# Stores of residual patches issued from ScalarE's queue instead of SyncE's in a recurrent sweep

## The chip, the core and the metric

The kernel runs on one core of a Trainium2 chip. The metric is device time in microseconds of one execution, median of the runs. TensorE (PE), VectorE (DVE), ScalarE (ACT), GpSimd (POOL) and SyncE (SP) each run their own list of instructions and meet at semaphores. All sixteen DMA engines serve the core.

## What is computed

Four layers on x of shape (4, 48, 256, 256), each `x = x + layer(group_norm(x))`. Layer 0 is channel attention, layer 3 a gated feed-forward net with a filter on 8x8 patches. Layers 1 and 2, the ones that matter here, are four recurrent sweeps over the image (down, up, right, left), each step a convolution over 5 pixels of the line before:

```
def step(w, b):
    def f(carry, inp):
        nxt = inp + _conv1d(carry, w, b)
        return (nxt, nxt)
    return f
...
l0 = R[Ww - 1]
_, l_rest = jax.lax.scan(step(left_w, left_b), l0, R[Ww - 2::-1])
...
x = x + _L2_conv_ref(_gn(x), ...)
x = x + _L3_conv_ref(_gn(x), ...)
```

The result of layer 2 is needed twice: as input of layer 3, and as the residual that layer 3 adds at its very end, there in the order of 8x8 patches.

## The kernel before

`build` (L2062) calls `right_left_phase` once for layer 1 and once for layer 2. The phase has a way there (256 columns to the right) and a way back (255 steps to the left). Only in layer 2 does it get the tensor `patches`; then the way back also writes the result a second time, reordered. "The second left way" below is this way back in layer 2.

The way back goes in blocks of 16 columns. Step r of block m is t = 255 + 16m + r. In one step:

- PE adds the convolution of the last line (nine 96x96 by 96x256 matmuls for each of two half lines, L276) onto a PSUM line that ACT has filled with the stored line of the way there.
- DVE splits the sum into a rounded part and a rest (`split`, L341 and L343), which the next step's matmuls read. It also takes statistics of the result tile (`measure`, L139).
- ACT runs, in this order, `fill` (L640, the PSUM line two steps ahead), `keep_state` (L647, PSUM line to `state`) and one `repack` (L658). `repack` copies a sixteenth of the finished tile of the block before into a patch buffer `px`; four of them make one part (a quarter of a tile), and each of the two `px` buffers holds one part. The repacking of block m-1 begins at step 4 of block m (REPACK_FROM = 4), so parts 0, 1, 2 are done with steps 7, 11 and 15 of block m and part 3 with step 3 of block m+1.
- POOL adds the kept line to the residual in a result tile (`place`, L733). There are three result tiles in turn.

The first repack of a part waits until the part before last, which used the same `px` buffer, has been stored (`px_stored`). ACT does nothing else meanwhile, and `fill` and `keep_state` of the next steps are behind it.

SP issues all transfers of the phase, in an order written out by hand (L599 to L617). For a block m it is:

- the tile store of block m-1 (`store_back`, L572, 3 MB, after the last `place`),
- part 3 of block m-2 (`store_patches`, L581),
- the residual load for block m+1 (`load_residual`, L558, 3 MB, after `measured` and after the store of the tile whose place it takes),
- parts 0 and 1 of block m-1,
- the line reload (`load_back`, L567, 3 MB of lines of the way there, after `fill` has read the buffer out, which is at step 13),
- part 2 of block m-1.

One part is two DMAs of 48 x 8 x 256 floats (two times 384 KB, rows of 1 KB). Tile stores, residual loads and line reloads are pairs of DMAs of 64 and of 32 rows of 8192 floats (32 KB each row).

After the last step ACT still has 20 repacks to do, and the phase ends when the last part has landed.

Of the kernel before, what the change touches and what calls it, by code (L numbers as in the profile page):

```python
# [24 lines left out]
B, C, H, W = 4, 48, 256, 256  # L25
C2 = 2 * C
BLK = 16
NB = H // BLK
# [81 lines left out]
def col_parts(name, t, wb, tile):  # L110


    if name in BY_COLUMN:
        block = t[wb].rearrange("h c k q s -> (h c) (k q s)")
        return [(block[part], tile[part]) for part in (UPPER, LOWER)]
    v = tile.rearrange("p (k q s) -> p k q s", q=2, s=B * SUB)
    if name in TURNED:
        return [(t[:, wb, wp].rearrange("hb hp c b s -> (hp c) hb (b s)")[part], v[part, :, wp])
                for wp in range(2) for part in (UPPER, LOWER)]
    return [(t[:, wb, hp, wp].rearrange("hb c b s -> c hb (b s)"), v[hp * C:(hp + 1) * C, :, wp])  # L120
            for hp in range(2) for wp in range(2)]
# [397 lines left out]
PX_PARTS = 4  # L519
# [4 lines left out]
def right_left_phase(nc, names, src, taps_right, taps_left, right, dst, residual, stats, patches=None):  # L524
# [4 lines left out]
    WHOLE_IN, BACK_OUT = (32 if n in BY_COLUMN else 64 for n in names)  # L529
    with Phase(nc, "rl") as ph:  # L530
# [4 lines left out]
        px = [ph.sb(f"px{k}", [C2, 64 // PX_PARTS, 128]) for k in range(2)] if patches is not None else None  # L535
# [5 lines left out]
        back_out = [ph.sem(f"back_out{k}") for k in range(3)]  # L541
        placed, measured = ph.sem("placed"), ph.sem("measured")
        px_made = ph.sem("px_made")
        px_stored = [ph.sem(f"px_stored{k}") for k in range(2)]
        block = ph.block()

        @block.sync
        def _(sp):
            def load(n, k):
                for d, s in col_parts("up", src, n, wide[k][:, :]):  # L550
                    sp.dma_start(s, d).then_inc(loaded[k], 16)

            def store(n, k):
                sp.dma_start(right[:, bass.ds(BLK * n, BLK)], lines[k][:, :, :, :]).then_inc(stored[k], 16)

            def load_residual(m):
                for d, s in col_parts(names[0], residual, NB - 1 - m, results[m % 3][:, :]):
                    sp.dma_start(s, d).then_inc(whole[m % 3], 16)  # L558

            def load_back(m):  # L560

                k = 1 - m % 2
                sp.wait_ge(ch.filled, BLK * m + BLK - 1)
                if m == 0:
                    sp.wait_ge(placed, 1)
                for part in (UPPER, LOWER):
                    sp.dma_start(lines[k][part], right[part, BLK * (LAST - 1 - m):BLK * (LAST - m)]).then_inc(back_in[k], 16)  # L567

            def store_back(m):
                sp.wait_ge(placed, BLK * m + BLK)  # L570
                for d, s in col_parts(names[1], dst, NB - 1 - m, results[m % 3][:, :]):
                    sp.dma_start(d, s).then_inc(back_out[m % 3], 16)  # L572

            def store_patches(m, q):
                if patches is None:
                    return
                sp.wait_ge(px_made, PX_PARTS * m + q + 1)
                n = NB - 1 - m
                for hp in range(2):
                    rows = patches[:, n % 2, hp, 8 * q:8 * q + 8, n // 2].rearrange("c x q n -> c x (q n)")  # L580
                    sp.dma_start(rows, px[q % 2][hp * C:(hp + 1) * C, :, :].rearrange("p (j q) n -> p j (q n)", q=2)).then_inc(px_stored[q % 2], 16)  # L581

            load(0, 0)
            load(1, 1)
            load_residual(0)
            with sp.Fori(0, LAST // 2) as i:
                for k in range(2):
                    ch.hold_stepped(sp, BLK * (2 * i + k) + BLK)
                    load(2 * i + k + 2, k)
                    store(2 * i + k, k)  # L590
            for c in range(CHAINS):
                sp.wait_ge(ch.stepped[c], BLK * (NB - 1))
            load_residual(1)
            for k in range(2):
                sp.wait_ge(stored[k], 16 * (LAST // 2))
            for c in range(CHAINS):
                sp.wait_ge(ch.stepped[c], BLK * NB)
            load_residual(2)
            for m in range(NB):  # L599
                if m >= 1:  # L600
                    store_back(m - 1)
                if m >= 2:
                    store_patches(m - 2, 3)
                    if m + 1 < NB:
                        sp.wait_ge(measured, m - 1)
                        sp.wait_ge(back_out[(m - 2) % 3], BACK_OUT * ((m - 2) // 3 + 1))
                        load_residual(m + 1)
                if m >= 1:
                    store_patches(m - 1, 0)
                    store_patches(m - 1, 1)  # L610
                if m < LAST:
                    load_back(m)
                if m >= 1:
                    store_patches(m - 1, 2)
            store_back(NB - 1)
            store_patches(NB - 2, 3)
            for q in range(PX_PARTS):  # L617
                store_patches(NB - 1, q)
            for k in range(3):
                sp.wait_ge(back_out[k], BACK_OUT * len(range(k, NB, 3)))  # L620
            if patches is not None:
                for k in range(2):
                    sp.wait_ge(px_stored[k], 16 * 2 * 2 * NB)

        @block.scalar
        def _(act):
            def fill(t):

                n, at = (STEPS - 1 - t) // BLK, (STEPS - 1 - t) % BLK
                if t - DEPTH < H:  # L630
                    for c in range(CHAINS):
                        act.wait_ge(ch.stepped[c], t - DEPTH + 1)
                else:
                    act.wait_ge(ch.copied, t - DEPTH - TURN)
                if n >= LAST:
                    for c in range(CHAINS):
                        act.wait_ge(ch.stepped[c], STEPS - t)
                elif at == BLK - 1:
                    act.wait_ge(back_in[n % 2], 32 * ((LAST - 1 - n) // 2 + 1))
                nc.scalar.copy(ch.line(t), lines[n % 2][:, at].rearrange("p b n -> p (b n)")).then_inc(ch.filled, 1)  # L640

            def keep_state(t):
                for c in range(CHAINS):
                    act.wait_ge(ch.rest[c], t + 1)
                if t - TURN > DEPTH:
                    act.wait_ge(placed, t - TURN - DEPTH + 1)
                nc.scalar.copy(state[:, t % DEPTH].rearrange("p b n -> p (b n)"), ch.line(t)).then_inc(ch.copied, 1)  # L647

            def repack(m, n):

                q, w, e = n // 4, n // 2 % 2, n % 2
                if n == 0:
                    act.wait_ge(placed, BLK * m + BLK)
                if n % 4 == 0 and PX_PARTS * m + q >= 2:
                    act.wait_ge(px_stored[q % 2], 32 * ((PX_PARTS * m + q) // 2))
                v = results[m % 3][:, :].rearrange("p (k q b e i j) -> p k q b e i j", k=NB, q=2, b=B, e=2, i=HALF // 2)
                o = px[q % 2][:, :, :].rearrange("p (j q) (b k e) -> p q b e k j", q=2, b=B, e=2)
                ins_ = nc.scalar.copy(o[:, w, :, e], v[:, :, w, :, e, q].rearrange("p k b j -> p b k j"))  # L658
                if n % 4 == 3:
                    ins_.then_inc(px_made, 1)  # L660

            fill(H)
            fill(H + 1)
            for t in range(H, STEPS):
                if t + 2 < STEPS:
                    fill(t + 2)
                keep_state(t)
                n = t - TURN - BLK - REPACK_FROM
                if patches is not None and n >= 0:
                    repack(n // BLK, n % BLK)  # L670
            if patches is not None:
                for n in range(BLK * NB - BLK - REPACK_FROM, BLK * NB):
                    repack(n // BLK, n % BLK)

        @block.tensor
        def _(pe):
# [1546 lines left out]
```

## Time and profile before

| | us |
|---|---|
| median of 3 runs | 9957.96 |
| lowest and highest run | 9957.05, 9973.75 |
| profiled execution, its own time | 9970.61 |
| span of the profiled execution | 9968.8 |
| PE busy | 9312.1 (93%) |
| DVE busy | 7567.0 (76%) |
| POOL busy | 4818.1 (48%) |
| ACT busy | 3297.2 (33%) |
| DMA, queue q1 (SP's) | 1718.10 MB, 69.1% of 16 engines |

Shares of busy time are means over all stages. PE is busy nearly throughout; in the slices between 6400 and 7100 us its digit falls to 8 and then 5 and the granted clock is below full in some stretches. In that stretch the DMA digit is at 8 to 9. All transfers of data are on one queue, q1; two others (q8, q14) carry instructions.

### The profile page before, as it was taken

How to read it: one execution, taken by the hardware profiler on the slowest of the kernel's cores; microseconds unless marked ns; L12 is line 12 of the kernel's file. 1: busy time of each engine (PE TensorE's matmuls, PEld its weight loads, DVE VectorE, ACT ScalarE, POOL GpSimd, SP SyncE). 2: the span in 40 equal slices, each digit the busy share in tenths (PEclk: the TensorE clock that was granted, in tenths of full speed). 3: DMA queues.
4: the chain of work that ended last, by engine and by line, in shares of the span. 5: the costliest groups of instructions: out<-in, count | busy, mean ns of one | idle time of the engine just before them, and what ended most of it. 6: DMA issues, size and time to landing. Idle time of an engine off the chain costs nothing. (4 is left out here: it accounts for less than half of the span.)

```text
span 9968.8 us, 201048 instructions
## 1 busy us (share of the span) xinstructions
PE 9312.1 (93%) x67960; PEld 8648.4 (87%) x67960; DVE 7567.0 (76%) x17507; ACT 3297.2 (33%) x3571; POOL 4818.1 (48%) x4443
## 2 busy tenths in 40 slices
PE   5999789997999899997999989988599999999989
PEld 5999756667999899997999989988599999999954
DVE  7778256556888688997888868878698888889954
ACT  2332145542235400343225510277433333333300
POOL 3555134334555455775555545656355454545500
PEclk9999699998999999998999999999799999999999
DMA  6553068777855555676875555599688888888879
GB/s 195 172 172 118 13 167 201 196 187 137 177 139 178 168 173 179 206 266 154 178 150 161 178 161 177 168 286 296 154 129 133 130 134 127 134 126 136 131 267 367
DMA packets 1283866, 1725.21 MB, mean 173 GB/s; under 512 B 834106, under 2 KB 1179520, under 8 KB 1208960
## 3 DMA queue, kind: packets, MB, share of 16 engines
q1 hardware_dynamic: 1283296, 1718.10, 69.1%
q8 instruction: 299, 4.90, 0.2%
q14 instruction: 271, 2.22, 0.1%
HBM read 845.92 MB, written 578.81 MB: 143 GB/s over the span
## 5 line engine op out<-in xcount | busy, mean ns | idle before, releaser
L276 PE MATMUL du_sum<-du_high,sw_down_high 96*96 96x256 f32 x6132 | 1080.4, 285 | 69.2 <-DVE du_high L323 42.2
L276 PE MATMUL du_sum<-du_low,sw_down_high 96*96 96x256 f32 x6132 | 1114.5, 290 | 0.2
L276 PE MATMUL du_sum<-du_high,sw_down_low 96*96 96x256 f32 x6132 | 1072.9, 283 | 1.0 <-issue 1.0
L733 POOL TENSOR_TENSOR rl_wide<-rl_wide,rl_state 96x512 f32<-96x512 f32 x510 | 843.9, 1655 | 384.3 <-ACT rl_state L647 384.3
L1816 PE MATMUL gf_four<-gf_full_high,l_w_hid_full_high 128*128 128x256 f32 x3072 | 884.4, 288 | 51.5 <-DMA gf_left<-gf_full_high 46.1
L971 POOL TENSOR_TENSOR gf_full_low<-gf_sums,gf_full_high 96x2080 fp32r<-96x2080 f32 x128 | 596.0, 4656 | 613.4 <-DVE gf_hid_a L1900 608.4
L276 PEld LDWEIGHTS du_sum<-du_high,sw_down_high 96*96 96x96 f32 x6132 | 824.5, 163 | 77.3 <-DVE du_high L323 44.1
L334 POOL TENSOR_TENSOR du_low<-du_lines,du_high 96x128 fp32r<-96x128 f32 (+1 forms) x1024 | 617.1, 603 | 563.2 <-DVE du_lines L324 563.2
L334 POOL TENSOR_TENSOR rl_low<-rl_lines,rl_high 96x128 fp32r<-96x128 f32 (+1 forms) x1024 | 616.8, 602 | 535.9 <-DVE rl_lines L324 535.9
L1816 PE MATMUL gf_four<-gf_full_low,l_w_hid_full_high 128*128 128x256 f32 x3072 | 869.8, 283 | 4.6 <-DMA gf_left<-gf_full_low 4.6
L1816 PE MATMUL gf_four<-gf_full_high,l_w_hid_full_low 128*128 128x256 f32 x3072 | 873.3, 284 | 0.0
L1816 PE MATMUL gf_four<-gf_left,l_w_hid_left_twice 128*128 128x256 f32 x3072 | 871.2, 284 | 0.0
L1816 PE MATMUL gf_four<-gf_left,l_w_hid_left_low 128*128 128x256 f32 x3072 | 869.8, 283 | 0.0
L334 POOL TENSOR_TENSOR du_low<-du_state,du_high 96x128 fp32r<-96x128 f32 x1020 | 615.4, 603 | 518.6 <-DVE du_state L324 518.6
L965 POOL TENSOR_TENSOR gf_sums<-gf_block 96x520 f32<-96x520 f32 x512 | 602.7, 1207 | 525.7 <-DVE gf_hid_a L1900 517.9
L276 PEld LDWEIGHTS du_sum<-du_high,sw_down_low 96*96 96x96 f32 x6132 | 827.7, 163 | 1.1 <-issue 1.1
L276 PEld LDWEIGHTS du_sum<-du_low,sw_down_high 96*96 96x96 f32 x6132 | 792.4, 163 | 37.1 <-issue 1.1
L439 ACT COPY du_wide<-du_state 96x512 f32<-96x512 f32 x510 | 624.0, 1224 | 508.8 <-DVE du_state L324 508.8
L1282 POOL TENSOR_TENSOR co_low<-co_raw,co_high 128x2880 fp32r<-128x2880 f32 x64 | 510.7, 7979 | 526.7 <-ACT co_high L1274 526.7
L640 ACT COPY rl_sum<-rl_lines 96x512 f32<-96x512 f32 x510 | 326.6, 641 | 1198.7 <-DVE rl_lines L324 1198.7
L1300 PE MATMUL co_x_rest<-co_high,co_pair 128*96 128x432 f32 x2048 | 709.4, 360 | 0.0
L971 POOL TENSOR_TENSOR va_full_low<-va_block,va_full_high 96x1300 fp32r<-96x1300 f32 x128 | 384.7, 3021 | 565.9 <-ACT va_full_high L921 565.9
(230 smaller groups left out, 25450.3 us busy)
## 6 DMA issues: line engine op xcount, KB each, us to landing
co_raw<-in_x_chunks SPq DMA_DIRECT2D x64, 1728.0 KB, 7.0
du_wide<-x SPq DMA_DIRECT2D x64, 1536.0 KB, 20.8
up<-du_wide SPq DMA_DIRECT2D x128, 768.0 KB, 12.3
down<-du_lines SPq DMA_DIRECT2D x28, 3072.0 KB, 27.4
right<-rl_lines SPq DMA_DIRECT2D x28, 3072.0 KB, 17.2
rl_wide<-up SPq DMA_DIRECT2D x64, 1024.0 KB, 10.5
rl_wide<-x SPq DMA_DIRECT2D x32, 2048.0 KB, 16.2
x<-rl_wide SPq DMA_DIRECT2D x32, 2048.0 KB, 10.8
```

What stands on the lines that cost most here:

```text
L276: mm = self.nc.tensor.matmul(self.half_line(r, c), w[0:kk, k, :], x[0:kk, (r - 1) % RING, 2 * c:2 * c + 2, k:k + PAIRS], start=(n == 0 and ...
L334: self.nc.gpsimd.tensor_tensor(self.low_of(r, 2 * c, nb), state[:, 0:nb], self.high_of(r, 2 * c, nb), ALU.subtract)\
L439: nc.scalar.copy(result(k, r), by_sub_block(state[:, (TURN + r) % DEPTH])).then_inc(placed, 1)
L640: nc.scalar.copy(ch.line(t), lines[n % 2][:, at].rearrange("p b n -> p (b n)")).then_inc(ch.filled, 1)
L733: nc.gpsimd.tensor_tensor(at, at, by_sub_block(row), ALU.add).then_inc(placed, 1)
L965: last = g.tensor_tensor(self.sums4[:, 4 * t:4 * t + 4, :], d[x], d[y], op)
L971: g.tensor_tensor(self.full["low"][u % self.slots][0:C2, :, :], rows, self.full["high"][u % self.slots][0:C2, :, :], ALU.subtract).then_in ...
L1282: nc.gpsimd.tensor_tensor(low[n % SPLITS][:, :, :], raw[n % RAW_TILES][:, 1:NR, :], high[n % SPLITS][:, 1:NR, :], ALU.subtract)\
L1300: nc.tensor.matmul(s[0:C2, 0:REACH * (hi - lo)], w, high[:, y:y + REACH, lo:hi], start=begin and at == a, stop=end and at == a + 1)
L1816: mm = nc.tensor.matmul(four[tile][t // 2][:, (t % 2) * HN:(t % 2 + 1) * HN], w[0:k, t, 128 * tile:128 * tile + 128], px[0:k, 4 * t + 2 * ...
```

## The change

`store_patches` moves from SP's list to ACT's. ACT now issues the two stores of a part directly ahead of the first repack of the next part (steps 8, 12, 0 and 4 of the blocks), after `fill` and `keep_state` of that step, and the last part after the last repack. The waits stay: `px_made` ahead of a store, `px_stored` ahead of a buffer's next use. On SP a wait on `px_made` is added ahead of the residual load, which had been implied by the store of part 3 that stood in front of it. The final wait for all patch stores moves to ACT too.

```
--- before.py
+++ after.py
             for m in range(NB):
                 if m >= 1:
                     store_back(m - 1)
-                if m >= 2:
-                    store_patches(m - 2, 3)
-                    if m + 1 < NB:
-                        sp.wait_ge(measured, m - 1)
-                        sp.wait_ge(back_out[(m - 2) % 3], BACK_OUT * ((m - 2) // 3 + 1))
-                        load_residual(m + 1)
-                if m >= 1:
-                    store_patches(m - 1, 0)
-                    store_patches(m - 1, 1)
+                if m >= 2 and m + 1 < NB:
+                    sp.wait_ge(measured, m - 1)
+                    if patches is not None:
+                        sp.wait_ge(px_made, PX_PARTS * (m - 1))
+                    sp.wait_ge(back_out[(m - 2) % 3], BACK_OUT * ((m - 2) // 3 + 1))
+                    load_residual(m + 1)
                 if m < LAST:
                     load_back(m)
-                if m >= 1:
-                    store_patches(m - 1, 2)
             store_back(NB - 1)
-            store_patches(NB - 2, 3)
-            for q in range(PX_PARTS):
-                store_patches(NB - 1, q)
...
+            def store_patches(m, q):
+                act.wait_ge(px_made, PX_PARTS * m + q + 1)
+                n = NB - 1 - m
+                for hp in range(2):
+                    rows = patches[:, n % 2, hp, 8 * q:8 * q + 8, n // 2].rearrange("c x q n -> c x (q n)")
+                    act.dma_start(rows, px[q % 2][hp * C:(hp + 1) * C, :, :].rearrange("p (j q) n -> p j (q n)", q=2)).then_inc(px_stored[q % 2], 16)
+
             fill(H)
             fill(H + 1)
             for t in range(H, STEPS):
...
                 n = t - TURN - BLK - REPACK_FROM
                 if patches is not None and n >= 0:
+                    if n and n % 4 == 0:
+                        store_patches((n - 1) // BLK, (n - 1) % BLK // 4)
                     repack(n // BLK, n % BLK)
             if patches is not None:
                 for n in range(BLK * NB - BLK - REPACK_FROM, BLK * NB):
+                    if n % 4 == 0:
+                        store_patches((n - 1) // BLK, (n - 1) % BLK // 4)
                     repack(n // BLK, n % BLK)
+                store_patches(NB - 1, PX_PARTS - 1)
+                for k in range(2):
+                    act.wait_ge(px_stored[k], 16 * 2 * 2 * NB)
```

SP's list in the middle of the second left way, before: a write to `lines` is a line reload, one to `x3` a tile store, one from `x2` a residual load, and each two to `patches` are one part, here parts 2 and 3 of one tile.

```order
L567 DMA rl39257_lines0<-right 64x8192
L567 DMA rl39257_lines0<-right 32x8192
L581 DMA patches<-rl39257_px0 48x8x256 x2
L572 DMA x3<-rl39257_wide1 64x8192
L572 DMA x3<-rl39257_wide1 32x8192
L581 DMA patches<-rl39257_px1 48x8x256 x2
L558 DMA rl39257_wide0<-x2 64x8192
L558 DMA rl39257_wide0<-x2 32x8192
```

The same place on SP with the change:

```order
L567 DMA rl39257_lines0<-right 64x8192
L567 DMA rl39257_lines0<-right 32x8192
L572 DMA x3<-rl39257_wide1 64x8192
L572 DMA x3<-rl39257_wide1 32x8192
L558 DMA rl39257_wide0<-x2 64x8192
L558 DMA rl39257_wide0<-x2 32x8192
```

The parts are gone from between the three big transfers, whose order among each other is as it was.

ACT's list with the change, from the last repack of a part to the first of the next (L620 is `fill`, L627 `keep_state`, L638 `repack`; in the list before, these are L640, L647 and L658, with no DMA among them):

```order
L638 COPY rl39257_px0<-rl39257_wide1 96x64x8
L620 COPY rl39257_sum1<-rl39257_lines0 96x512
L627 COPY rl39257_state<-rl39257_sum3 96x512
L647 DMA patches<-rl39257_px0 48x8x256 x2
L638 COPY rl39257_px1<-rl39257_wide1 96x64x8
```

Two DMA issues now stand between `keep_state` and `repack` in every fourth step.

## Rows read from the trace of the kernel before

**Rows 1.** Source view, `keep_state` (L647): left way of layer 1, then of layer 2.

```profile
L647 ACT COPY rl_state<-rl_sum x255: 582/584/587, 4042.5 to 4597.8; 96x512 f32<-96x512 f32 x128
...
L647 ACT COPY rl_state<-rl_sum x255: 572/584/629, 6401.8 to 7070.0; 96x512 f32<-96x512 f32 x128
```

**Rows 2.** Waits in the second left way: who waited for whom, us, times, longest.

```profile
ACT rl_px L658 <- DMA patches<-rl_px: 115.9, 31, 11.3
...
PE rl_sum L276 <- ACT rl_sum L640: 74.9, 26, 8.1
```

**Rows 3.** Timeline of ACT around one such wait (start us, us).

```profile
6631.03 1.14 ACT L658 COPY rl_px<-rl_wide 96x512 f32<-96x512 f32 x1
...
6635.12 1.20 ACT L658 COPY rl_px<-rl_wide 96x512 f32<-96x512 f32 x1
...
6641.83 1.06 ACT L658 COPY rl_px<-rl_wide 96x512 f32<-96x512 f32 x1 [4.51 <-DMA patches<-rl_px]
```

**Rows 4.** Timeline of SP's issues over the same block.

```profile
6601.48 1.14 SPq L567 DMA_DIRECT2D rl_lines<-right  x2
6608.39 0.83 SPq L581 DMA_DIRECT2D patches<-rl_px  x2
6609.26 2.94 SPq L572 DMA_DIRECT2D x<-rl_wide  x2
6618.02 1.38 SPq L581 DMA_DIRECT2D patches<-rl_px  x2
6619.49 4.68 SPq L558 DMA_DIRECT2D rl_wide<-x  x2
6626.75 10.46 SPq L581 DMA_DIRECT2D patches<-rl_px  x4
6643.41 1.14 SPq L567 DMA_DIRECT2D rl_lines<-right  x2
```

**Rows 5.** Windows of that block, one transfer each; last columns PEclk, DMA share, GB/s.

```profile
6602.00:6612.00 10.00, 10.00 (x64) 10.00 (x63) 6.20 (x15) 7.79 (x12) 6.32 (x4) 0.72 1.03 315
6612.30:6615.50 3.20, 3.20 (x29) 3.20 (x28) 3.10 (x9) 3.15 (x5) 2.36 (x2) 1.00 0.85 293
6615.50:6622.50 7.00, 7.00 (x60) 7.00 (x59) 6.76 (x17) 6.85 (x11) 5.40 (x4) 1.00 1.05 423
6622.50:6626.50 4.00, 4.00 (x36) 4.00 (x35) 3.90 (x10) 3.89 (x6) 2.96 (x3) 1.00 0.82 193
6626.50:6637.00 10.50, 10.40 (x87) 10.17 (x86) 9.98 (x24) 9.32 (x15) 7.61 (x5) 1.00 1.07 305
6637.00:6643.50 6.50, 2.71 (x23) 2.47 (x21) 4.08 (x10) 1.99 (x4) 1.67 (x2) 0.86 0.72 242
```

**Rows 6.** DMA view of two of these windows, 6602 to 6612 and 6637 to 6643.5.

```profile
DMA packets 112, 3.15 MB, mean 315 GB/s; under 512 B 16, under 2 KB 16, under 8 KB 16
...
DMA packets 1579, 1.57 MB, mean 242 GB/s; under 512 B 76, under 2 KB 1578, under 8 KB 1578
```

**Rows 7.** Source view of L581: all issues, then one part alone on the queue (7104 to 7106).

```profile
L581 SPq DMA_DIRECT2D patches<-rl_px x128: 315/408/2662, 6451.5 to 7104.9; - x128
...
DMA to landing us min/median/max: 3.9/8.9/22.1
...
DMA to landing us min/median/max: 3.9/4.4/4.8
```

**Rows 8.** Windows of the two left ways: most of layer 1's, most of layer 2's.

```profile
4061.00:4543.00 482.00, 482.00 (x3970) 482.00 (x3969) 462.80 (x1093) 236.22 (x440) 365.85 (x221) 1.00 0.78 263
6460.00:7040.00 580.00, 504.99 (x3848) 498.75 (x3847) 458.52 (x1069) 449.59 (x643) 352.64 (x214) 0.92 0.90 285
```

**Rows 9.** Timeline of ACT after the last step of the second left way.

```profile
7076.92 3.73 ACT L658 COPY rl_px<-rl_wide 96x512 f32<-96x512 f32 x4 [1.75 <-DMA patches<-rl_px]
7091.94 7.18 ACT L658 COPY rl_px<-rl_wide 96x512 f32<-96x512 f32 x8 [11.28 <-DMA patches<-rl_px]
7100.82 3.69 ACT L658 COPY rl_px<-rl_wide 96x512 f32<-96x512 f32 x4 [1.71 <-DMA patches<-rl_px]
```

More of the change, by code:

```diff
@@ L572, in store_back @@
                     sp.dma_start(d, s).then_inc(back_out[m % 3], 16)
[L574 to L581, printed above, removed]
             load(0, 0)
@@ L601, in _ @@
                     store_back(m - 1)
-                if m >= 2:
-                    store_patches(m - 2, 3)
-                    if m + 1 < NB:
-                        sp.wait_ge(measured, m - 1)
-                        sp.wait_ge(back_out[(m - 2) % 3], BACK_OUT * ((m - 2) // 3 + 1))
-                        load_residual(m + 1)
-                if m >= 1:
-                    store_patches(m - 1, 0)
-                    store_patches(m - 1, 1)
+                if m >= 2 and m + 1 < NB:
[4 more added lines that the diff above has]
+                    load_residual(m + 1)
                 if m < LAST:
                     load_back(m)
-                if m >= 1:
-                    store_patches(m - 1, 2)
             store_back(NB - 1)
-            store_patches(NB - 2, 3)
-            for q in range(PX_PARTS):
-                store_patches(NB - 1, q)
             for k in range(3):
                 sp.wait_ge(back_out[k], BACK_OUT * len(range(k, NB, 3)))
-            if patches is not None:
-                for k in range(2):
-                    sp.wait_ge(px_stored[k], 16 * 2 * 2 * NB)
         @block.scalar
```

## Prediction, made before the changed kernel ran

> **What bounds the stage now.** I compared first the two left ways, which differ in the patches alone [rows 1]. Layer 1's 255 steps go from 4042.5 to 4597.8, 555.3 us, or 555.3 / 254 = 2.19 us a step. Layer 2's go from 6401.8 to 7070.0, 668.2 us. So 112.9 us are lost in layer 2, and nothing outside this way is touched by the change.
>
> Then the waits [rows 2]: ACT waits 115.9 us in 31 pieces before `repack` for patches to be stored, and PE waits 74.9 us for ACT's `fill`. Three of ACT's waits lie behind the last step, 1.75 + 11.28 + 1.71 = 14.7 us [rows 9]; 28 waits with 101.2 us lie in the way. The loss is 112.9 / 101.2 = 1.12 times these, since PE's granted clock is also below full for a while after a stall: 0.72 in the first ten us of the block in rows 5, 1.00 later on.
>
> Why does ACT wait? SP's issues [rows 4] beside the windows [rows 5, 6] show one queue that is emptied in order. The line reload moves its 96 pieces of 32 KB in 10.0 us, part 2 takes 3.2, the tile store 7.0, part 3 4.0, the residual load 10.5, and parts 0 and 1 together 6.5 (1536 pieces of 1 KB). That is 41.2 us of a block that lasts 42 (reload to reload, 6601.5 to 6643.4). Part 0 was issued at 6626.75 just behind the residual load, which left the queue at 6637; ACT's `repack` at step 12, which needs part 0's buffer, waited 4.51 us until 6641.8 [rows 3]. Alone on the queue a part lands 3.9 and 4.8 us after its two issues [rows 7], 5.2 from the first issue, while four steps give it 4 x 2.19 = 8.8. So the transfer in front is what makes ACT wait, but the queue has little air: the DMA share is 0.90 over most of layer 2's way against 0.78 in layer 1's [rows 8].
>
> **The change, part by part.**
>
> *128 issues leave SP and come to ACT.* Median 408 ns each [rows 7], 52 us in all. On SP they were waited for by nobody but the transfers behind them. On ACT eight issues add 3.3 us to a block. ACT's own cycle when it catches up is (6635.12 - 6631.03) / 2 = 2.04 us [rows 3], so 16 steps leave 16 x (2.19 - 2.04) = 2.4 us of cover. At worst 0.9 us a block, 14 us over 15 blocks; I take 0, since half of an issue lies under `keep_state` of 0.58 us that still runs. If ACT's queue is backed up, an issue can last 2.66 us, as the longest on SP did [rows 7], 2.25 more, and `fill` and `keep_state` are queued behind it.
>
> *SP's added wait* on `px_made` stands where part 3's store waited for the same repack: 0. The final wait on ACT replaces SP's: 0.
>
> *The big transfers no longer have parts in front of them.* The residual load can follow the tile store at once, some 4 us sooner. Its user is POOL's next block, so by itself this earns nothing.
>
> *The parts no longer stand behind a big transfer in one queue; they share the engines with it.* This carries the sum, and no row shows two data queues at once. While the big transfers run, the DMA share is 1.03 to 1.07 [rows 5]: an engine works on about one piece at a time, so a part's pieces get between the big ones, not beside them. Big pieces cost 16 x 10.0 x 1.03 / 96 = 1.72 us of an engine, small ones 16 x 6.5 x 0.72 / 1536 = 0.05 us. An engine has 6 big pieces of a transfer and 48 small ones of a part. The two ends: the engine changes queue after every piece, and a part gets one small piece for each big one; or it shares by time, and a part is through in about twice its 3.2 us. I take the first end, because every row has whole pieces following each other on an engine and none shows a piece being cut or held for another.
>
> With it I walk through a block; 0 is ACT's `repack` at step 12. Part 1 is issued there; the line reload starts pushing at 3 (6643.4 to 6644.6 against 6641.8), when part 1 is nearly through; I allow 2 us of wait at step 16, so that is at 8.8 + 2 = 10.8. Part 2 is issued there. The reload runs until 13 and the tile store from 13 to 20. Step 19's `repack` is at 10.8 + 6.6 = 17.4 and done by 19, so the residual load follows without a gap, 20 to 30.5. In these 20 us some 2 + 6 + 6 = 14 big pieces pass and part 2 has got 14 of its 48. The other 34 need 34 / 48 x 3.2 = 2.3 us and about one us to land: 34. Step 20, at 10.8 + 8.8 = 19.6, needs that buffer: **ACT waits some 14 to 15 us**. PE stops two steps later, having used up its filled lines. Part 3, behind part 2, is there by 37.5, before step 24 at 43. Part 0 of the next tile finds the queue empty. So 2 + 15 = 17 us of wait a block, in the 13 blocks (m = 2 to 14) that have all three transfers: 221 us, times 1.12, 247 us, in place of 112.9: **+134 us**.
>
> *The end.* After the last step the tile store stood in front of parts 3 and 0 and cost the wait of 11.28 us [rows 9]. With two queues, part 3 still waits out the store (7 us), then ACT has 16 repacks of 0.93 and two short waits: -7 us, between -11 and 0.
>
> **Sum**: +134 - 7 + 0 = +127 on the profiled execution's 9970.6, 10098; the median of the runs shown is 12.6 below that execution, so **10085 us**. If part 2 gets through sooner, so that ACT waits 9 us a block instead of 17, it is 13 x 9 x 1.12 = 131 against 112.9 and -7: +11, about 9970; with two issues a block held for 2.25 us more, 58 us on top: 10143. Own range of this forecast: 9985 to 10150.
>
> **The rivals.**
>
> *Faster: the parts get through beside the big transfers.* If a turn of the small queue holds a dozen pieces or more, or time is shared, part 2 needs 4 turns: 4 x 1.72 + 2.4 = 9.3 us from issue, against 8.8 at hand and a little slack in ACT. ACT's waits all but vanish. For it: 5.2 us alone is well inside four steps. Against it: the engines then have to carry 0.90 x 580 us of work in less time; filled to 0.97 the 580 become 538 [rows 8], -42 us, with the end about -47; if transfers overlap better than that, up to -113 - 7. It gives **9913 us**, 9838 to 9945. It decides at about ten small pieces to a turn.
> The Trainium skill ("DMA: Bandwidth & Descriptors", section "Queues, rings and completion order") states that an engine goes round the queues and drains a whole packet, typically 9 to 17 descriptors, from one before it switches. No row here shows two such queues. By this rule, with patch pieces as the descriptors, the sum would be this rival's, 9913 instead of 10085.
>
> *No difference: the wait only changes its place.* With some four small pieces to a turn, part 2 needs 12 turns and is through at about 27 in the walk above, a wait of 8.5 us a block in place of 7.2 (101.2 / 14). 13 x 8.5 x 1.12 = 124 against 112.9 and -7: **9962 us**. The same comes out if the full queue alone sets the block, 41.2 of 42 us, whoever issues.
> The Trainium skill (same page, "Issuing engines are not separate DMA queues") says that issuing from several engines saves only the issue time, as all share the same 16 engines. SP's issue time bounds nothing here, so by that the median would stay at 9958.
>
> *The change does not act.* ACT's list has the DMAs where the diff says, so I give this nothing.
>
> **How the numbers follow.** The forecast has 0.53, all of it slower by over 0.2% (20 us, about what a measurement of this kernel can tell from no change). The faster rival has 0.33, all faster. The unchanged one has 0.14, of which 0.01 slower. So faster 0.33, same 0.13, slower 0.54. The range goes from 9890, which takes in the upper half of the faster rival, to 10150: it leaves out some 0.12 below and 0.05 above.
>
> **What would show it.** Right: 13 waits of ACT before L658 of some 15 us, at the first repack of a tile (step 20 of the walk), each ended by patch stores; landings of part 2 over 20 us after issue while a tile store and a residual load run; the second left way at about 800 us; the mean DMA share down towards 0.75. The step on ACT's issues is right if they stay near 0.4 us and none precedes a PE wait. Wrong: landings of all parts under 9 us, ACT's waits under 20 us in sum and a way of some 625 us mean the faster rival; waits of 100 us at other steps and a way of 665 us the unchanged one. A wait of POOL for the residual or of `fill` for reloaded lines would be a mechanism that I have not counted.

## The result and the profile after

The changed kernel takes 10221.95 us (median of 4 runs, 10201.08 to 10230.97), the kernel before on the same chip 9965.85: ratio 1.0254, 95% interval 1.024 to 1.0268, so 256 us slower. The profiled execution took 10230.0 us, 259 more than that of before.

The page's table of DMA queues shows that the change acts; q10 is ACT's new queue (packets, MB, share of 16 engines):

```profile
q1 hardware_dynamic: 1232096, 1667.76, 65.8%
q10 hardware_dynamic: 51200, 50.34, 1.8%
```

The time is lost in the second left way alone. The source view of `keep_state` (now L627) from 6370 us on:

```profile
L627 ACT COPY rl_state<-rl_sum x255: 571/583/627, 6382.7 to 7316.5; 96x512 f32<-96x512 f32 x128
```

The way takes 7316.5 - 6382.7 = 933.8 us, where it took 668.2 [rows 1]: +265.6. The phases ahead of it were 19.1 us shorter (6382.7 against 6401.8), those behind it some 11 longer; the change touches neither, and in the profiles of the runs below the way begins anywhere between 6374.6 and 6402.3. The waits from 6390 to 7500 us, who for whom, total, times, longest (compare [rows 2]):

```profile
ACT rl_px L638 <- DMA patches<-rl_px: 372.7, 17, 29.0
PE rl_sum L276 <- ACT rl_sum L620: 343.6, 15, 27.9
...
ACT rl_px L638 <- issue: 15.8, 42, 1.7
```

The same view for the way alone has 14 of ACT's waits, 358.4 us:

```profile
ACT rl_px L638 <- DMA patches<-rl_px: 358.4, 14, 29.0
```

One wait a block, then, 25.6 us on average, in place of 28 short ones. PE's 15 waits for `fill` are the same stops seen one engine on. The timeline of ACT (start us, us) shows where it waits in one block; the repack at 6757.60 is step 12, the prediction's 0:

```profile
6738.00 1.07 ACT L638 COPY rl_px<-rl_wide 96x512 f32<-96x512 f32 x1 [27.76 <-DMA patches<-rl_px]
...
6756.71 0.85 ACTq L647 DMA_DIRECT2D patches<-rl_px  x2
6757.60 1.17 ACT L638 COPY rl_px<-rl_wide 96x512 f32<-96x512 f32 x1 [0.33 <-issue]
...
6765.45 0.87 ACTq L647 DMA_DIRECT2D patches<-rl_px  x2
6766.36 1.18 ACT L638 COPY rl_px<-rl_wide 96x512 f32<-96x512 f32 x1 [0.35 <-issue]
...
6774.20 1.48 ACTq L647 DMA_DIRECT2D patches<-rl_px  x2
6803.23 1.07 ACT L638 COPY rl_px<-rl_wide 96x512 f32<-96x512 f32 x1 [28.47 <-DMA patches<-rl_px]
```

Part 2 is issued at 6765.45, part 3 at 6774.20; the next repack needs part 2's buffer and comes at 6803.23, 65.2 us after the one at 6738.00. A block before took 42 us. SP's issues in that block, without parts in front of them (compare [rows 4]):

```profile
6759.28 1.35 SPq L567 DMA_DIRECT2D rl_lines<-right  x2
6765.64 1.15 SPq L572 DMA_DIRECT2D x<-rl_wide  x2
6773.78 1.14 SPq L558 DMA_DIRECT2D rl_wide<-x  x2
```

The source view gives the time from issue to landing of these transfers; first the reload of 6759.28, then part 2, then the residual load of 6773.78:

```profile
DMA to landing us min/median/max: 14.2/15.7/17.2
...
DMA to landing us min/median/max: 31.7/34.5/37.3
...
DMA to landing us min/median/max: 19.5/23.5/27.6
```

Maximum: the second DMA of each. The reload is there at 6759.84 + 17.2 = 6777.0, the residual at 6774.34 + 27.6 = 6801.9, and part 2 at 6765.81 + 37.3 = 6803.1, just before ACT goes on. Alone a part landed in 4.8 [rows 7]. What the engines did in between, in the DMA view of five stretches (6765.5 to 6771.5, 6765.5 to 6774, 6774 to 6788, 6788 to 6796, 6796 to 6803):

```profile
q1 hardware_dynamic: 58, 1.44, 116.2%
...
q1 hardware_dynamic: 83, 1.90, 99.4%
q10 hardware_dynamic: 59, 0.06, 3.2%
...
DMA packets 378, 4.95 MB, mean 354 GB/s; under 512 B 44, under 2 KB 232, under 8 KB 232
...
q1 hardware_dynamic: 189, 4.75, 97.5%
q10 hardware_dynamic: 188, 0.19, 4.3%
...
q1 hardware_dynamic: 58, 1.31, 73.5%
q10 hardware_dynamic: 500, 0.49, 20.4%
...
GB/s 70 76 88 111 135 141 181 217 217 222 211 222 222 222 234 234 392 170 170 170 170 158 135 293 59 47 23 23 23 23 18 23 23 29 23 23 23 23 23 23
...
q10 hardware_dynamic: 809, 0.79, 32.7%
q1 hardware_dynamic: 11, 0.07, 2.4%
```

In the first 6 us after its issue part 2 moves nothing: q10 has no row. From 6774 to 6788 the two queues move 189 and 188 pieces, one for one, and by bytes 25 to 1. (44 of them are under 512 B. They are q1's, since q10's 0.19 MB are 188 times 1 KB; so some 145 pieces of 32 KB stand against the 188.) Only after 6788 do the parts get through, and in the last 2.5 us of the stretch to 6803 the rate is 23 GB/s, where it was 211 to 234 from 6797.2 to 6798.8: a tenth, as if few of the sixteen engines still had pieces of the parts. So part 2 is held through reload, tile store and residual load, and then by the last engines.

### The profile page after: what moved, and what is told of

Same layout as the page of the kernel before. It is cut to its first block and busy times, and to the rows that moved or that the text cites. A ratio compares the mean times of both kernels' runs of the same rounds, so it can differ in the third digit from the quotient of the medians.

```text
span 10228.2 us, 201049 instructions
## 1 busy us (share of the span) xinstructions
PE 9320.4 (91%) x67960; PEld 8665.6 (85%) x67960; DVE 7556.3 (74%) x17507; ACT 3294.1 (32%) x3571; POOL 4809.4 (47%) x4443
## 5 line engine op out<-in xcount | busy, mean ns | idle before, releaser
L276 PE MATMUL rl_sum<-rl_high,sw_left_high 96*96 96x256 f32 x3060 | 550.6, 289 | 343.6 <-ACT rl_sum L620 343.6
L276 PEld LDWEIGHTS rl_sum<-rl_high,sw_left_high 96*96 96x96 f32 x3060 | 423.7, 167 | 347.3 <-issue 340.8
L620 ACT COPY rl_sum<-rl_lines 96x512 f32<-96x512 f32 x510 | 327.4, 642 | 1197.9 <-DVE rl_lines L324 1197.9
```

The source lines that it names most:

```text
L276: mm = self.nc.tensor.matmul(self.half_line(r, c), w[0:kk, k, :], x[0:kk, (r - 1) % RING, 2 * c:2 * c + 2, k:k + PAIRS], start=(n == 0 and ...
```

## The experiments

The theory after the result was the prediction's: a part's pieces take turns with the big ones, so its time hangs on the number of turns (theory A of the first runs). The rivals stand in each expectation. The ratio is always to the kernel before, run beside it (medians 9965.9 to 9974.1); "over before" is the difference to that.

**Cutting the big pieces.** Changed kernel; the big transfers of layer 2 in pieces of 4 KB instead of 32.

```
+            def cut(v):
+                if patches is None:
+                    return [v]
+                v = v.rearrange("p (y x s) -> p x y s", x=2, y=4)
+                return [v[:, 0], v[:, 1]]
...
-                    sp.dma_start(d, s).then_inc(back_out[m % 3], 16)
+                    for to, of in zip(cut(d), cut(s)):
+                        sp.dma_start(to, of).then_inc(back_out[m % 3], 16)
...
```

> The changed kernel, but the tile stores, residual loads and line reloads of layer 2 (second left way included) go in pieces of 4 KB instead of 32 KB; the bytes and the order of SP's queue are the same, only each pair of DMAs becomes four. Theory A (an engine takes one piece from each queue in turn, whatever their sizes): a part's 48 pieces per engine then need 48 turns of some 0.2 us, so part 2 lands 10 to 14 us after its issue instead of 37.6; ACT's waits before the repack fall from 372.7 us to under 80; time 9900 to 9990. Theory B (the loss comes from ACT issuing the stores, or from the three big transfers that follow each other without a gap, whatever the pieces): waits stay over 300 us, time 10180 to 10260.

Measured: 10102.6 us, ratio 1.0139 (1.0122 to 1.0156), 136 over before. ACT's waits fell, but to 210.2 us, not under 80. Both theories' numbers missed: A's for a rescue, B's for none. The turns themselves held: from 6710 to 6722 q1 and q10 moved 878 and 875 pieces. But part 2 of that block landed 18.0 us after its issue, sooner than the 37.3 above and later than the 10 to 14 of theory A. Shorter turns help; they don't free the parts.

**Larger pieces of the parts.** Changed kernel; `patches` laid out so that a row of a part is one piece of 8 KB.

```
...
-    patches = nc.dram_tensor("patches", [C, 2, 2, 32, W // 32, 2, B * H // 8], F32).ap()
+    patches = nc.dram_tensor("patches", [C, W // 32, 2, 2, 32, 2, B * H // 8], F32).ap()
```

> The changed kernel, but the patches lie in another order in HBM, so that a part is written in pieces of 8 KB (3 per engine and DMA) and not of 1 KB; the last phase reads them in pieces of 1 KB in turn, so that the result is the same. Theory A: part 2 needs 6 turns per engine instead of 48, some 6 x 1.7 us, and lands 11 to 16 us after its issue; ACT's waits fall from 372.7 us to 40 to 120; time 9930 to 10010, of which up to 30 us may be the slower reading in the last phase. Theory B: waits stay over 300 us, time 10180 to 10280.

Measured: 10123.92 us, ratio 1.0154 (1.0137 to 1.0171), 157 over before; waits 230.3 us in 29 pieces where 40 to 120 were expected. Each DMA of a part now has three pieces for an engine instead of 24, and still lands late: part 2 of one block 18.2 us after its issue, while q1 and q10 moved 134 and 138 pieces (6738.5 to 6750), one for one again. So again part of the loss is gone and part is left. Some 11 of the 157 us are the last phase's: its first and last `fi_scaled` lie 385.7 us apart, 374.9 in the kernel before.

**An eighth of the parts.** Changed kernel; each store writes one row of eight, so seven eighths of the patch copy are left out, and the last phase reads its residual from another tensor.

```
-                    rows = patches[:, n % 2, hp, 8 * q:8 * q + 8, n // 2].rearrange("c x q n -> c x (q n)")
+                    rows = patches[:, n % 2, hp, 8 * q:8 * q + 1, n // 2].rearrange("c x q n -> c x (q n)")
...
```

> The changed kernel, but each store of patches writes only an eighth of its rows (48 pieces of 1 KB per DMA, 3 per engine), and the last phase reads its residual from another tensor of the same size (so the added residual is not the right one). All 128 issues on ACT, all waits and the order on SP stay. Theory A: the issues on ACT cost next to nothing; part 2 needs 6 turns at most; ACT's waits are under 40 us and the second left way takes 560 to 600 us (layer 1's takes 555.3); the big transfers land as in layer 1 (reload 13.3, tile store 12.5, residual 19.7 us for the second DMA of each); time 9840 to 9900. Theory B, issues on ACT hold up the recurrence: way over 640 us, time over 9940.

Measured: 9949.54 us, ratio 0.9984 (0.9974 to 0.9994). The source view of the stores: part 1's two issues at 6709 with the queues nearly empty, then part 2's at 6727 beside reload and tile store:

```profile
DMA to landing us min/median/max: 2.5/2.6/2.6
...
DMA to landing us min/median/max: 11.0/12.8/14.6
```

Six pieces for an engine per part, and still 14.6 us from issue to landing. ACT waits 92.5 us in the way, 25 times, though few bytes are stored. The time and the way (7062.4 - 6402.3 = 660.1 us) are within B's numbers, but not for B's reason: the waits for ACT's own issues are 11.7 us in all. From 6727.4 to 6732.4, the 5 us behind part 2's issue, q1 moves 51 pieces and q10 none. So beside the big transfers even a tiny part is late, by a late start and its few turns. The other seven eighths of the pieces are what turns that into 256 us.

**The order without the second queue.** Kernel before, everything on SP, but in the order that the transfers take in the changed kernel: store, residual, then parts 2, 3, 0, 1, then reload.

```
+                if m >= 2 and m + 1 < NB:
...
+                    load_residual(m + 1)
                 if m >= 2:
+                    store_patches(m - 2, 2)
                     store_patches(m - 2, 3)
...
-                if m >= 1:
-                    store_patches(m - 1, 2)
```

> One queue with the order that the change makes: SP issues all transfers as in the kernel before, but parts 2 and 3 stand behind the residual load instead of around the tile store, as they are served with the change; ACT issues nothing. Theory A (the change loses by the order, and beyond that by the two queues sharing the engines, which lengthens the three big transfers): here the big transfers land as in layer 1, the residual load some 33 us after the reload's issue instead of 42.6, part 2 some 4 us later, ACT waits about 20 us a block at step 20 instead of 28; time 10090 to 10160. Theory B (the order alone makes the whole loss, the second queue costs nothing more): waits of 26 to 30 us, time 10190 to 10260.

Measured: 10197.12 us, ratio 1.0233 (1.0218 to 1.0249), 229.5 over before. In the way ACT waits 14 times, 330.1 us, at the same step:

```profile
ACT rl_px L660 <- DMA patches<-rl_px: 330.1, 14, 26.8
...
6797.34 1.07 ACT L660 COPY rl_px<-rl_wide 96x512 f32<-96x512 f32 x1 [24.18 <-DMA patches<-rl_px]
```

The time is in theory B's range; the waits, 330.1 / 14 = 23.6 us a block, lie between the two theories'. Nothing is shared between queues here, and 229.5 us are lost, nearly the 256: the parts come behind a reload, a store and a residual load that follow each other without a gap. So such an order is enough for a loss of this size. It doesn't show that the turns cost nothing: here the order was written by hand, with the change it comes about by the one-for-one turns, and the two runs that changed the pieces alone gave back 120 and 99 us.

**Putting the order back on two queues, step by step.** Changed kernel; SP waits for parts to land before it issues: the residual load for part 2 (first line below), the reload for part 1 (second), both.

```
+                        sp.wait_ge(px_stored[0], 32 * (2 * (m - 2) + 2))
...
+                        sp.wait_ge(px_stored[1], 32 * (2 * (m - 1) + 1))
                     load_back(m)
```

> The changed kernel with one more wait on SP: the residual load is issued only when part 2 of the tile two blocks back has been stored. Theory A: the small queue finds the engines free after the tile store, part 2 lands 4 to 6 us after that, so the wait of 28 us at step 20 becomes 13 to 17; part 3 is then caught beside the residual load and ACT waits another 3 to 9 us at step 24; time 10080 to 10190. Theory B: a later residual load can only lengthen the block: time 10210 to 10330.

> The changed kernel with one more wait on SP: the line reload is issued only when part 1 of the tile under repacking has been stored (some 3.5 us later than with the change). If the reload is lengthened (17.1 us to landing against 13.3 in layer 1) because part 1 is still on the engines when it begins, it lands 13 to 14 us after its issue here and at the same moment as with the change, and the time is within 30 us of the changed kernel's 10222. If it is lengthened by part 2 and the tile store that come while it runs, it still needs 16 to 18 us, everything behind it is 3.5 us later and the time is 10240 to 10290.

> The changed kernel in which SP issues the residual load only after part 2 of the tile before has landed, and the line reload only after part 1 has landed: the two holds that were run apart (10135.56 and 10173.8 us against 10221.95) in one kernel. Theory A (each hold takes its own stretch of the wait away): the gains add, 48 + 86 = 134 us, so 10070 to 10110, longest wait of ACT under 17 us. Theory B (both stand for the same thing, the transfers that follow each other without a gap while part 2 is due; a hold only shifts the queue): 10125 to 10180, as with one of them. In both the kernel before stays ahead.

Measured: residual held 10135.56 us, ratio 1.0174 (1.0157 to 1.0191), 169 over before, longest wait 17.6 us; the time is theory A's, but the second wait a block did not come (14 waits in the way). Reload held 10173.8, ratio 1.0207 (1.0191 to 1.0223), 206 over; here the reload lands at most 14.0 us after issue, where the changed kernel's took 17.2 in the block above:

```profile
L567 SPq DMA_DIRECT2D rl_lines<-right x26: 515/549/584, 6463.0 to 7169.1; - x26
...
DMA to landing us min/median/max: 8.5/12.1/14.0
```

Its expectation held for the landing and missed by 18 us for the time: holding back the reload, which starts beside the tail of part 1 in the changed kernel, gained 48 us. Both held: 10097.87, ratio 1.0136 (1.0121 to 1.0152), 131 over, as theory A there said: the gains of 86 and 48 add up (134 expected of 10221.95, 124 measured), so the two holds remove different pieces of the wait.

Then the whole order of before on two queues: the tile store waits for part 2, the residual load for part 3, the reload for part 1.

```
+                    if patches is not None and m >= 2:
+                        sp.wait_ge(px_stored[0], 32 * (2 * (m - 2) + 2))
                     store_back(m - 1)
...
+                        sp.wait_ge(px_stored[1], 32 * (2 * (m - 2) + 2))
...
+                        sp.wait_ge(px_stored[1], 32 * (2 * (m - 1) + 1))
                     load_back(m)
```

> The changed kernel, stores of the patches still on ACT's queue, with three waits on SP that give the transfers the order of the kernel before: the tile store only after part 2 of the tile before has landed, the residual load only after part 3, the line reload only after part 1. Theory A (the order is what costs, not the second queue): ACT's longest wait under 9 us, its waits 90 to 160 us in sum, and 9970 to 10040 us, above the kernel before by the one or two us from the end of a transfer to its landing and the next start, three times a block. Theory B (the second queue costs by itself): above 10070 us, close to the 10097.87 us of the two holds.

Measured: 10057.79 us, ratio 1.0085 (1.0071 to 1.0099), 84 over before; between the two theories' numbers. ACT's waits for landed parts are below those of before now (82.6 against 115.9 us [rows 2]), but another wait has grown. The waits of this kernel and its ACT timeline:

```profile
ACT rl_px L643 <- issue: 109.3, 42, 6.1
ACT rl_px L643 <- DMA patches<-rl_px: 82.6, 18, 12.4
...
6727.15 6.24 ACTq L652 DMA_DIRECT2D patches<-rl_px  x2
6733.49 1.07 ACT L643 COPY rl_px<-rl_wide 96x512 f32<-96x512 f32 x1 [5.78 <-issue]
...
6758.01 0.85 ACTq L652 DMA_DIRECT2D patches<-rl_px  x2
```

The two issues of a part last 6.24 us while the tile store (issued at 6720.12) runs, and 0.85 us with no big transfer under way; `fill` and `keep_state` are queued behind them. So the second queue has a price of its own here, an issue that holds ACT: both waits together are 191.9 us, 76 more than before, close to the 84. In the changed kernel the waits for issues were 15.8 us in all, and so with the reload held; with the residual load held they were 49.4, with both holds 47.6. Why ACT's issues last longer in this arrangement than in that one stays open.

**Larger pieces, order of before, one queue.** Kernel before with the parts in pieces of 8 KB: once as 64 + 32 rows with both halves in one DMA, the last phase reading with four DMAs per channel; once with the layout of the second run.

```
-                for hp in range(2):
...
+                rows = patches[n // 2, n % 2].rearrange("h c x q n -> (h c) (x q n)")
+                for part in (UPPER, LOWER):
+                    sp.dma_start(rows[part, 2048 * q:2048 * q + 2048], px[q % 2][part].rearrange("p j n -> p (j n)")).then_inc(px_stored[q % 2], 16)
...
```

> The kernel before (one queue, its order), but the patches lie in another order in HBM, so that a part is stored as 64 and 32 rows of 8 KB, six rows per engine, instead of twice 48 rows cut in 1 KB; the last phase reads them in four DMAs per channel, in pieces of 1 KB. If the full queue sets the block (41.2 of 42 us), each part that takes 2.5 us instead of 3.2 to 4.0 takes some 3 to 5 us off a block: ACT's waits before the repack fall from 115.9 us to under 70, time 9900 to 9950. If the block is set by the wait behind the residual load alone, waits stay over 95 us and the time is 9945 to 9985.

> The kernel before, all transfers on SP's queue in its order, with the patches tensor laid out so that a row of a part is one piece of 8 KB instead of eight of 1 KB; each part is still two DMAs of 48 rows, and the last phase reads pieces of 1 KB in one DMA per channel. Theory A (the stage's gain of 39 us in the run with 64 + 32 rows came from the larger pieces): the same gain without the dearer reads, ACT's waits 80 to 95 us, 9920 to 9945 us. Theory B (it came from dividing a part into 64 + 32 rows that go to all sixteen engines alike): ACT's waits stay at 105 to 120 us and the time within 15 us of the kernel before.

Measured: the first 10028.38 us, ratio 1.0068 (1.0054 to 1.0081), a miss of both ranges, as are ACT's waits, 86.1 us. Its second left way is shorter, 7035.5 - 6387.4 = 648.1 us against 668.2, but the last phase, which reads the new layout, grew: the first and last `fi_scaled` lie 9974.2 - 9517.3 = 456.9 us apart, where it was 9931.0 - 9556.1 = 374.9 before. (Of the 39 us that the next expectation calls the stage's gain, 14.4 are an earlier start, 6387.4 against 6401.8; way and end together gained some 25.) The second 9961.74, ratio 0.9997 (0.9988 to 1.0006): no difference. B's time came, A's did not; ACT's waits, 101.2 us, lie between the two. The way was 11.8 us shorter (7048.4 - 6392.0 = 656.4), the last phase 6 us longer (381.0 between first and last `fi_scaled`). No run that does the whole work beats the kernel before.

## Why the prediction was right in its direction and wrong in its size

*Right.* Slower, in the second left way alone. One wait a block at step 20 of the walk, in front of the first repack of a tile, ended by patch stores: 13 such waits were forecast, 14 are there. Parts 0 and 1 find a free queue (part 1 of the block above landed within 5.4 us). By 6788 part 2 had moved 15.4 of its 48 pieces an engine (59 up to 6774 and 188 more, 247 / 16), where the walk gave 14 for the gapless stretch. That the counts agree is in part luck: the walk takes turns from the issue on, while no piece moved for 6 us and then 59 against 25 of q1 up to 6774. ACT's issues near 0.4 us, as the source view says (minimum, median, maximum in ns):

```profile
L647 ACTq DMA_DIRECT2D patches<-rl_px x128: 322/446/5457, 6433.0 to 7353.1; - x128
```

The longest, 5.5 us, lay under a wait for a part. The waits of `rl_px` for issues are 15.8 us in sum, just above the 14 us of the upper bound; I took 0. SP's added wait on `px_made` lasts (waits of SP):

```profile
SPq L597 <- ACT rl_px L638: 89.9, 13, 7.2
```

In the block above it ends at 6773.8, while the tile store issued before it runs until 6787.5, so the 0 holds there.

*Wrong: the term "ACT waits some 14 to 15 us".* The forecast was 2 + 15 = 17 us a block, 221 us in sum and 247 us of way. Measured were 358.4 us in sum, and 933.8 - 555.3 = 378.5 us of way above layer 1's, so 1.06 per us of wait instead of 1.12. With 112.9 taken off that is +265.6 where +134 stood. Against the walk, 0 at 6757.60:

- Step 20 came at 6774.76 (6803.23 - 28.47), 17.2 instead of 19.6. The 2 us that I allowed before step 16 did not occur, and ACT had caught up. 2.4 us more wait.
- The big transfers ran gapless until about 6796, 38.4 instead of 30.5. I had taken 10.0, 7.0 and 10.5 us from the windows of [rows 5], where the transfers don't meet the parts' pieces. That is 8 us more. Some 3.4 of it may be the reload's start in the tail of part 1 (holding it back gained 48 us in 14 blocks).
- "The other 34 need 34 / 48 x 3.2 = 2.3 us and about one us to land": from 6796 to 6803.1 it was 7 us instead of 3.3. I counted with sixteen engines that finish together; the rate of 23 GB/s at the end speaks for their finishing apart.

2.4 + 8 + 3.7 = 14 us; 14.4 forecast at step 20 plus 14 is the 28.5 measured there. The windows have another trap: they count a piece where it begins, so a transfer lands some us after its window closes (the residual load's window of [rows 5] ends at 6637.0, and in the walk I let the next begin at once).

*Wrong: the end, "-7".* The stretch is 7368.0 - 7316.5 = 51.5 us from the last step to the norm's last small matmul, 49.5 before: the wait behind the last tile store is 12.50 us in place of 11.28 [rows 9]. 2 us lost, not 7 gained.

*Too narrow: the cause.* The prediction had the big transfers close up in its walk, but let the turns between two queues carry the sum. The run on one queue shows that standing behind these transfers costs 229.5 us without any turns. The runs with other pieces show that the turns set how far behind a part falls: part 2 landed in 18.0 and 18.2 us instead of 37.3, and 120 and 99 us of the 256 came back. How the 256 us divide between the two is not shown. In the kernel before, parts stood between the big transfers and each got through in its turn.

*The rivals.* The faster one needed about ten small pieces to a turn; in this trace 188 pieces of q10 stand against 189 of q1 in 14 us. The Trainium skill ("DMA: Bandwidth & Descriptors", section "Queues, rings and completion order") lets an engine drain a packet of typically 9 to 17 descriptors from one queue before it switches. With a 1 KB piece as the descriptor that rule does not describe these counts, and the measurement decides. The one without a difference fell too: not every issue place is equal. The Trainium skill (same page, section "Issuing engines are not separate DMA queues") has the issue time as the only gain from a second engine. No run that does the whole work shows a gain, and with the order of before the second queue still cost 84 us.

## What to carry to other kernels

Where one queue is full, its order is a schedule: a small store between two big transfers keeps them apart and gets through itself. Moving it to another queue removed both here, and its time from issue to landing became nearly the rest of the big transfers (37.3 us), so compare that with the steps that its buffer allows (8.8 us here) before moving it. As the two queues took turns by the piece, count a transfer's pieces and not its bytes. Where the new order can be written on the old queue, that run tells what the order costs without the second queue.

## What the runs showed of the hardware that was not expected

- A second queue's first piece moved only after more than 6 us beside a busy one: 58 pieces of q1 and none of q10 from 6765.5 to 6771.5, with the part issued at 6765.45. With the reload held it was over 3 us (45 pieces of q1, none of q10 from 6703.6 to 6707, issue at 6703.56); what sets the delay stays open.
- Two queues took turns piece for piece, whatever the size: 189 to 188 with 32 KB against 1 KB, 878 to 875 with 4 KB against 1 KB, 134 to 138 with 32 KB against 8 KB (pieces under 512 B counted).
- The last 2.5 us of 7 ran at 23 GB/s after 211 to 234, as if the sixteen engines did not finish the parts together.
- Two issues on ACT took 0.85 us with no big transfer under way and 6.24 us behind one of SP's.
